# State-space layer and mixture of experts on eight cores: y summed in channel form, routing wait filled otherwise, side work re-sorted

## The edit

- TensorE sums y with the identity as the stationary operand and the products as moving operand of 256 columns, into yacc by channel and half of the tokens. The copies of y and its transposes back are gone; VectorE multiplies yacc by the gate directly. The projection's result stands in banks 4 and 5.
- The last state is scanned and weighed in two halves of the tokens, behind the weighing of the state before.
- The scores are split in three bf16 parts by ScalarE and GpSimd while VectorE finds the top two; one product with the mask follows, in place of five steps (ROUTE_STEPS 20 to 16).
- One shared up product goes ahead of the wait for the routing, half of one shared down product ahead of the first expert's weight broadcast; relu and square of the shared expert run by part.
- Fills: UNIT_FILL 3 to 0, LAST_FILL (6, 4, 0) to (2, 0, 0), the two for y gone, two less at the start.
- Near inputs: TensorE 7 to 9, VectorE 6 to 3, GpSimd 3 to 4. Own inputs: six on TensorE as before, other states. Which states' C products GpSimd makes is changed.
- Expert weights are loaded at units 4, 5, 9 and 16 in place of ahead of unit 0 and at 0, 1 and 8. The side work is placed anew on all engines; the copies "ut" of chunk 1 and "br" of chunks 2 and 3 move from VectorE to ScalarE, and "bt" of chunk 2 stays there.

```diff
-PE_INPUT = {'near': (4, 6, 9, 11, 12, 13, 14), 'far': (0, 5, 7, 9, 10, 12, 13, 15), 'own': (2, 3, 9, 12, 13, 14)}
-DVE_INPUT = {'near': (0, 1, 3, 5, 10, 15), 'far': (3, 4), 'own': ()}
-DIAG_ACT = {'near': (13, 14), 'far': (0,), 'own': (2, 3, 9)}
+PE_INPUT = {'near': (3, 4, 5, 6, 9, 10, 12, 13, 14), 'far': (0, 5, 7, 9, 10, 12, 13, 15), 'own': (1, 2, 3, 6, 8, 14)}
+DVE_INPUT = {'near': (0, 1, 15), 'far': (3, 4), 'own': ()}
+DIAG_ACT = {'near': (10, 13), 'far': (0,), 'own': (2, 3, 6)}
 ACT_AHEAD = 1
-POOL_C = (2, 3, 10, 12)
+POOL_C = (0, 5, 11, 13)
 DIAG_AHEAD = 2
 C_AHEAD, SUM_LAG, WEIGH_LAG, POOL_LAG = 0, 3, 1, 3
 
-START_FILL, OWN_FILL, UNIT_FILL = 18, 8, 3
-LAST_FILL = (6, 4, 0)
-CHAIN_FILL = {"y": 2, "gated": 0, "xn2": 6, "second": 2, "route": 5}
+START_FILL, OWN_FILL, UNIT_FILL = 18, 8, 0
+LAST_FILL = (2, 0, 0)
+CHAIN_FILL = {"gated": 0, "xn2": 6, "second": 2, "route": 5}
 BATCHES = ((0, 0, 4), (1, 0, 1), (1, 1, 4), (2, 0, 4), (3, 0, 4))
 HEAD = 1
 PE_CONV = ((0, 1), (1, 1), (2, 1), (3, 0), (3, 1))
...
     "pe": {
-        0: [("fill", 0, 2), ("turn", 0, 0), ("bias", 0, 0), ("fill", 0, 4), ("head", 1, 0), ("conv", 0, 1), ("turn", 1, 0),
-            ("br", 0, 0), ("z", 0, 0), ("z", 0, 1), ("turn", 2, 0)],
-        1: [("conv", 1, 1)],
-        3: [("bt", 0, 0), ("ut", 0, 0), ("z", 1, 0)],
-        4: [("conv", 2, 1)],
+        0: [("turn", 0, 0), ("fill", 0, 0), ("bias", 0, 0), ("head", 1, 0), ("fill", 0, 4), ("conv", 0, 1), ("turn", 1, 0),
+            ("z", 0, 0), ("z", 0, 1)],
+        1: [("br", 0, 0), ("turn", 2, 0), ("conv", 1, 1)],
+        2: [("bt", 0, 0), ("ut", 0, 0), ("z", 1, 0)],
+        3: [("conv", 2, 1)],
         6: [("z", 1, 1)],
-        7: [("br", 1, 0)],
-        9: [("bt", 1, 0)],
-        11: [("ut", 1, 0)],
-        12: [("z", 2, 0), ("z", 2, 1)],
-        14: [("br", 2, 0), ("ut", 2, 0)],
-        15: [("bt", 2, 0)],
-        17: [("turn", 3, 0)],
-        21: [("conv", 3, 0), ("conv", 3, 1), ("gate", 3, 0)],
-        22: [("gate", 3, 1)],
-        24: [("z", 3, 0)],
-        30: [("z", 3, 1)],
-        32: [("br", 3, 0)],
-        36: [("bt", 3, 0)],
+        9: [("br", 1, 0), ("ut", 1, 0)],
+        11: [("bt", 1, 0), ("z", 2, 0)],
+        13: [("z", 2, 1)],
+        14: [("br", 2, 0), ("bt", 2, 0), ("ut", 2, 0)],
+        15: [("turn", 3, 0)],
+        21: [("conv", 3, 0)],
+        22: [("conv", 3, 1)],
+        24: [("gate", 3, 0)],
+        25: [("gate", 3, 1), ("z", 3, 0)],
+        29: [("z", 3, 1)],
+        33: [("br", 3, 0)],
+        39: [("bt", 3, 0)],
         45: [("ut", 3, 0)],
     },
...
     "dve": {
-        0: [("stats", 0, 0), ("shift", 0, 0), ("norm", 0, 1), ("stats", 1, 0), ("shift", 1, 0), ("norm", 1, 0), ("bias", 0, 0),
-            ("stats", 2, 0), ("head", 1, 0), ("shift", 2, 0), ("conv", 0, 0), ("stats", 3, 0), ("norm", 1, 1), ("br", 0, 0),
-            ("delta", 0, 0), ("R", 0, 0), ("delta", 0, 1), ("shift", 3, 0), ("R", 0, 1), ("conv", 1, 0)],
+        0: [("stats", 0, 0), ("stats", 1, 0), ("shift", 0, 0), ("bias", 0, 0), ("shift", 1, 0), ("norm", 0, 1), ("norm", 1, 0),
+            ("stats", 2, 0), ("head", 1, 0), ("conv", 0, 0), ("shift", 2, 0), ("norm", 1, 1), ("stats", 3, 0), ("delta", 0, 0),
+            ("R", 0, 0), ("shift", 3, 0), ("br", 0, 0), ("delta", 0, 1), ("R", 0, 1), ("conv", 1, 0)],
         1: [("conv", 2, 0), ("ut", 0, 0)],
-        5: [("delta", 1, 0)],
+        3: [("delta", 1, 0), ("R", 1, 0)],
         6: [("stats", 4, 0), ("delta", 1, 1)],
-        8: [("bt", 1, 0)],
-        9: [("R", 1, 0)],
-        10: [("ut", 1, 0)],
-        11: [("R", 1, 1), ("const", 0, 0), ("delta", 2, 0)],
-        12: [("halo", 3, 0), ("shift", 4, 0)],
-        13: [("R", 2, 0), ("delta", 2, 1), ("R", 2, 1), ("norm", 3, 0), ("br", 2, 0)],
-        14: [("ut", 2, 0)],
-        29: [("delta", 3, 0), ("delta", 3, 1)],
-        32: [("br", 3, 0)],
-        35: [("bt", 3, 0)],
+        8: [("shift", 4, 0)],
+        10: [("bt", 1, 0), ("halo", 3, 0), ("const", 0, 0)],
+        11: [("R", 1, 1)],
+        13: [("delta", 2, 0), ("delta", 2, 1)],
+        14: [("R", 2, 0), ("R", 2, 1), ("norm", 3, 0), ("ut", 2, 0)],
+        30: [("delta", 3, 0), ("delta", 3, 1)],
+        42: [("bt", 3, 0)],
     },
     "pool": {
-        0: [("experts", 0, 1), ("u", 0, 0)],
-        1: [("experts", 0, 2), ("u", 0, 1)],
-        8: [("experts", 0, 3), ("u", 1, 0)],
+        1: [("u", 0, 0), ("u", 0, 1)],
+        4: [("experts", 0, 0), ("u", 1, 0)],
+        5: [("experts", 0, 1)],
+        9: [("experts", 0, 2)],
         11: [("u", 1, 1)],
-        12: [("u", 2, 0)],
-        16: [("u", 2, 1)],
-        35: [("u", 3, 0)],
-        37: [("u", 3, 1), ("rest", 3, 0)],
-        41: [("rest", 3, 1)],
+        16: [("experts", 0, 3), ("u", 2, 0)],
+        18: [("u", 2, 1)],
+        35: [("u", 3, 0), ("u", 3, 1), ("rest", 3, 0)],
+        47: [("rest", 3, 1)],
     },
 }
 
...
-        yacc = work.rearrange("p i (k d) -> p (i k) d", d=D)
+        yacc = work.rearrange("p j (h t) -> p j h t", h=DH)
         turned = wk[:, 2:4].rearrange("p j (h t) -> p j h t", h=DH)
 
         last_up = (wk[:, 0:HM - 1, 0:CH // 2], slot[1][:, :, 0:CH // 2])
         last_rest = (wk[:, HM - 1, 0:CH // 2], wk[:, HM, 0:CH // 2])
-        oacc = slot[0].rearrange("p i (k d) -> p (i k) d", d=D)
+        attn = slot[0].rearrange("p i (k d) -> p (i k) d", d=D)
+        oacc = attn
         shared_banks = slot[1]
 
 
...
-            load_experts(0)
             made = 0
             for q, (part, n, h) in enumerate(units):
                 for step, c, i in STEPS["pool"].get(q, ()):
@@ -669,6 +669,15 @@
             for n in range(N - POOL_LAG, N):
                 if n in POOL_C:
                     weigh(n)
+
+            pool.wait_ge(route_step, 2)
+            pool.wait_ge(score_split, 1)
+            g.tensor_tensor(score_parts[:, :, 1, :], scores[:], score_parts[:, :, 0, :], ALU.subtract).then_inc(score_split, 1)
+            g.tensor_tensor(rem1[:], scores[:], score_parts[:, :, 0, :], ALU.subtract).then_inc(score_split, 1)
+            pool.wait_ge(score_split, 3)
+            g.tensor_tensor(rem2[:], rem1[:], score_parts[:, :, 1, :], ALU.subtract).then_inc(score_split, 1)
+            pool.wait_ge(score_split, 4)
+            g.tensor_copy(score_parts[:, :, 2, :], rem2[:]).then_inc(score_split, 1)
 
 
         @block.scalar
...
-            act.wait_ge(y_summed, N)
-            s.copy(ysb[:, 0:2], yacc[:, 0:2]).then_inc(y_copied, 1)
             for j in range(2):
                 two = slice(2 * j, 2 * j + 2)
                 act.wait_ge(stats2, 4 * (j + 1))
@@ -882,16 +889,19 @@
             s.copy(xn2T[:, :, 0:2 * P], turned[:, 0]).then_inc(xn2_copied, 1)
             act.wait_ge(score_mm, 1)
             s.activation(score_e[:], wk[:, 0, 0:KT * E].rearrange("p (k e) -> p k e", e=E), ACT.Exp, scale=-1.0).then_inc(score_exp, 1)
+            act.wait_ge(route_step, 2)
+            s.copy(score_parts[:, :, 0, :], scores[:]).then_inc(score_split, 1)
             act.wait_ge(sh_up_mm, 1)
             s.activation(shr[:, HM - 1, :], wk[:, 1, :], ACT.Relu).then_inc(sh_relu, 1)
             act.wait_ge(sh_relu, 1)
             s.activation(shr[:, HM - 1, :], shr[:, HM - 1, :], ACT.Square).then_inc(sh_squared, 1)
             act.wait_ge(sw_turned, 1)
             s.copy(swT3[:], wk[0:3 * E, 0, 0:CH // 2].bitcast(BF16)).then_inc(sw_copied, 1)
-            act.wait_ge(sh_up_mm, HM)
-            s.activation(shr[:, 0:HM - 1, :], shared_banks, ACT.Relu).then_inc(sh_relu, 1)
-            act.wait_ge(sh_relu, 2)
-            s.activation(shr[:, 0:HM - 1, :], shr[:, 0:HM - 1, :], ACT.Square).then_inc(sh_squared, 1)
+            for j in range(HM - 1):
+                act.wait_ge(sh_up_mm, j + 2)
+                s.activation(shr[:, j, :], shared_banks[:, j], ACT.Relu).then_inc(sh_relu, 1)
+                act.wait_ge(sh_relu, j + 2)
+                s.activation(shr[:, j, :], shr[:, j, :], ACT.Square).then_inc(sh_squared, 1)
             for e in range(E):
                 if e >= 2:
                     act.wait_ge(squared, e - 1)
...
-            def scan(n):
+            def scan(n, part=slice(0, CH)):
                 q = FIRST_OWN + n
-                wait_operands(q)
                 dec, inp = operands(q)
-                if n >= H_RING:
-                    dve.wait_ge(*weighted(n - H_RING))
+                if part.start == 0:
+                    wait_operands(q)
+                    if n >= H_RING:
+                        dve.wait_ge(*weighted(n - H_RING))
+                else:
+                    dve.wait_ge(half_scanned, 1)
                 for h in range(DH):
-                    last = v.tensor_tensor_scan(hb[:, n % H_RING, h, :], both(dec)[:, h], both(inp)[:, h],
-                                                h_first[:, h, n:n + 1], ALU.mult, ALU.add)
-                last.then_inc(used, 1)
-
-            def weigh(n):
```

(130 more changed lines are left out.)

## What the kernel has to compute

```python
# attn part, on layernorm(x): xc = silu(conv4(x)); delta = softplus(xc @ Wd.T + bd)
# Bm = xc @ Wb.T; Cm = xc @ Wc.T; A = -exp(log_a)   (16 states)
def step(h, inputs):
    dt, bt, ct, xt_ = inputs
    decay = jnp.exp(A[None] * dt[:, :, None])
    inp = dt[:, :, None] * xt_[:, :, None] * bt[:, None, :]
    h = decay * h + inp
    y = jnp.einsum('bdn,bn->bd', h, ct)
    return (h, y)
gate = jax.nn.sigmoid(jnp.einsum('bld,ed->ble', x, Wg) + bg)
return jnp.einsum('bld,ed->ble', y * gate, Wo) + bo
...
# ffn part, on layernorm(x1)
scores = jax.nn.sigmoid((xf @ gate_w.T).astype(jnp.float32))
_, sel = jax.lax.top_k(scores + expert_bias, TOP_K)
# each chosen expert: square(relu(score * x @ w_up)) @ w_down in bf16
hs = jnp.square(jax.nn.relu(xf @ shared_w_up.T))
shared_out = hs @ shared_w_down.T
out = combined.reshape(-1, TOP_K, dim).sum(axis=1) + shared_out
```

## Where the time went without the edit

| what | value |
|---|---|
| median of 3 runs | 254.32 us (254.24 to 254.67) |
| the profiled execution's own time | 254.67 us |
| its span on the slowest core (6) | 252.9 us |
| spans of all cores | 249.0 to 252.9 us |
| mean granted TensorE clock, cores 0 to 7 | 0.932 to 0.952 |
| busy share: PE, DVE, ACT, POOL | 83%, 76%, 59%, 40% |
| chain that ended last: PE, DVE, issue, POOL | 47%, 21%, 13%, 9% |

### One profiled run, no edit

One profiled execution on the slowest core, in us unless ns is written; L12 is line 12 of the kernel. 1 busy time (PEld: TensorE's weight loads), 2 busy tenths in 40 slices (PEclk: granted clock), 3 DMA queues, 4 the chain that ended last, 5 costly groups with the idle time before them and its releaser, 6 DMA issues.

```text
span 252.9 us, 3402 instructions; the slowest of 8 cores (249.0 to 252.9 us)
## 1 busy us (share of the span) xinstructions
PE 209.8 (83%) x1139; PEld 137.8 (54%) x1149; DVE 192.8 (76%) x348; ACT 149.3 (59%) x229; POOL 100.6 (40%) x70
## 2 busy tenths in 40 slices
PE   8588555797879559999989989487897999899994
PEld 3233122354627258457789857256685765456563
DVE  3773629959896955999978999999999766254673
ACT  2544678799839077999899993472702033253452
POOL 1130520638302129509999984978252000000000
PEclk9959959689979998999999999979999999999999
DMA  5879394055400056233363221040000000000002
GB/s 135 283 93 137 66 200 97 10 124 80 97 0 4 10 154 252 94 89 138 104 167 101 84 86 41 0 114 13 0 3 0 0 0 3 1 0 0 4 0 83
DMA packets 8257, 18.11 MB, mean 72 GB/s; under 512 B 1072, under 2 KB 3632, under 8 KB 8112
## 3 DMA queue, kind: packets, MB, share of 16 engines
q1 hardware_dynamic: 6656, 14.47, 19.1%
q0 software_dynamic: 1152, 3.15, 8.2%
q10 hardware_dynamic: 432, 0.29, 0.5%
HBM read 20.26 MB, written 0.79 MB: 83 GB/s over the span
## 4 chain that ended last, share of the span: by engine, by line
PE 47%; DVE 21%; issue 13%; POOL 9%; ACT 4%; DMA 3%; DVEq 0%; SPq 0%; POOLq 0%; ACTq 0%
PE banks L1395 8%; POOL ring L636 7%; PE banks L1315 6%; PE banks L1325 5%; DVE xin L1118 5%; PE banks L1563 4%; PE banks L1555 4%; PE banks L1421 4%; PE banks L1428 3%; DVE xn L1131 3%; PE banks L1273 3%; PE banks L1517 2%; DVE ring L1107 2%; DVE ring L1104 2%; DMA xin<-x 2%
## 5 line engine op out<-in xcount | busy, mean ns | idle before, releaser
L1395 PE MATMUL banks<-diag,uT 128*128 128x128 f32 x464 | 57.1, 280 | 7.1 <-ACT diag L830 2.9
L1395 PEld LDWEIGHTS banks<-diag,uT 128*128 128x128 f32 x464 | 55.0, 195 | 11.9 <-issue 7.3
L1107 DVE SCALAR_TENSOR_TENSOR ring<-banks,ring 128x1024 f32<-128x1024 f32 x32 | 38.0, 1219 | 6.1 <-PE banks L1395 4.7
L636 POOL TENSOR_TENSOR ring<-u,Bb 128x1024 f32<-128x1024 f32 x12 | 28.1, 2365 | 17.3 <-DMA Bb<-bc_far 17.3
L1428 PE MATMUL banks<-still 128*128 128x512 bf16 x98 | 28.7, 421 | 1.4 <-DVE still L912 1.1
L854 ACT ACTIVATE banks<-delta_own,negA 128x512 f32<-128x512 f32 x20 | 13.0, 680 | 23.2 <-DVE xin L1118 23.2
L1104 DVE SCALAR_TENSOR_TENSOR ring<-banks,ring 128x512 f32<-128x512 f32 x32 | 20.6, 684 | 7.2 <-PE banks L1395 4.6
L639 POOL TENSOR_TENSOR ring<-u_own,Bb 128x1024 f32<-128x1024 f32 x10 | 23.5, 2362 | 2.5 <-issue 1.3
L1118 DVE TENSOR_TENSOR_SCAN xin<-banks,h_first,ring 128x512 f32<-128x512 f32 x20 | 24.3, 1265 | 0.0
L603 POOL TENSOR_TENSOR u<-delta,xc 128x512 f32<-128x512 f32 x6 | 8.7, 1445 | 29.9 <-DVE delta L975 29.9
L1325 PE MATMUL banks<-xc,wf 128*128 128x512 f32 x32 | 19.1, 725 | 0.0
(11 more groups left out here) (166 smaller groups left out, 351.9 us busy)
## 6 DMA issues: line engine op xcount, KB each, us to landing
Bb<-bc_far SPq DMA_DIRECT2D x8, 512.0 KB, 4.2
Bb<-bc_own SPq DMA_DIRECT2D x4, 512.0 KB, 3.7
wuT<-w_up POOLq DMA_DIRECT2D x4, 384.0 KB, 7.4
wdT<-w_down POOLq DMA_DIRECT2D x4, 384.0 KB, 9.8
Bb<-bc_near SPq DMA_DIRECT2D x3, 512.0 KB, 6.9
xpT<-w_tail SPq DMA_DIRECT2D x1, 1032.0 KB, 6.9
xin<-x SPq DMA_DIRECT2D x2, 512.0 KB, 8.9
Cb<-bc_own SPq DMA_DIRECT2D x4, 256.0 KB, 5.6
```

Of the source, the lines that this page charges most:

```text
L636: g.tensor_tensor(sum_in_sbuf(q), u[:, h, a:b], row, ALU.mult).then_inc(input_pool, 1)
L1107: last = v.scalar_tensor_tensor(out=drop, in0=keep, scalar=1.0, in1=drop, op0=ALU.mult, op1=ALU.mult, accum_out=acc[:, 1, h, n:n + 1])
L1395: last = t.matmul(sum_in_psum(q)[:, col:col + P], uT[:, a // P + k, i * P:(i + 1) * P], diag[:, d % DIAGS, k * P:(k + 1) * P], start=True, ...
```

## Forecast, written ahead of the run

DVE bounds the own-chunk stage, PE the chain behind it, and neither is full in the near units. Savings of 2.4 + 0.9 + 0.8 = 4.1 us give 250.2 us, within 247.3 and 253.7.

## On the chip

Faster: a run takes 2.4% less time than it did.

The kernel after takes 248.9 us (median of 5 runs, 245.97 to 249.28) against 254.5 us (254.24 to 255.66): ratio 0.976, 95% interval 0.973 to 0.979, so 5.6 us less. The profiled execution is the shortest of the five (245.97 us), so stretches read from it come out some 3 us better in sum than the median; the other four have no trace.

What follows compares the result with a forecast made beforehand.

Steps and rivals of the forecast that it cites:

- the moved inputs: Near units: some 6 us off DVE, two products to PE at 1.9 us each, one to GpSimd; net 0.8 us saved.
- The turn of y: Between last y sums and output projection: channel form lets the projection start at about 200.1 instead of 202.50, 2.4 us saved.
- The own stage: Own-chunk stage before the tail: stays bound by DVE, with or without its fills; 0 us gained.
- The routing wait: PE's idle 1.0 us before the transposes of the shares: a shared product moved ahead and the score split win 0.9 us.
- The rival path: Added 3.8 us of matmuls fall on PE's near-unit chain, clock falls to 0.82 as own stage ends: 256.8 us; slower 0.11.
- own stage and tail together: Own-chunk stage through y's turn and the routing wait: 3.3 us saved in the tail, 0 in the own stage.

## Review

### Why the prediction was right in its total and wrong in its steps

**The main cause.** Most of the gain lies in the near units, where three inputs went from VectorE to TensorE and GpSimd. The tail of the change (y in channel form, the routing wait) with the own stage's tables, on the rest of the kernel before, took 252.6 us; the whole change takes 248.9. So everything ahead of the own stage brought 3.7 of the 5.6 us. With the near inputs alone put back in the new kernel it took 257.3 us, slower than the 254.6 us of the kernel before beside it. With inputs and expert loads both put back it took 253.3 us; with the loads alone put back about 251 (two executions, 249.86 and 251.76). By the traces the new makers shorten the near units from 54.8 to 49.0 us with early loads (of which the far units, at 52.8 in place of 51.2 us, take 1.6 back), and from 58.6 to 49.2 with late ones.

**The step that failed most: the moved inputs at 0.8 us.** The prediction counted 6 us off VectorE and 3.8 onto TensorE, and netted them to 0.8, since neither engine was over 85% busy. Both counts were fair: with early loads, the near units hold 45.5 us of VectorE's work with the old makers and 40.0 with the new (medians of the cores). The netting was wrong. VectorE's idle time there hardly changed (9.3 and 9.0 us), so nearly all that it lost came off the stage, while TensorE took its added work in time that it had spent waiting. On core 4 it idled 12.6 of 54 us, 8.3 of it for three kinds of short work of VectorE (delta, and two copies), queued in order behind inputs of 1.2 us. With the inputs away, those waits shrank to 2.3 us; over the eight cores such waits went from 8.1 to 3.6 us (medians). In time the moved inputs brought about 2.4 us with early loads (253.2 and 250.8 us without the executions at a lower clock; an estimate, as only two stand behind the second).

**A term that the prediction did not have: when the expert weights are loaded.** The new kernel loads them later. Put early again in the new kernel, they made the near units start at 38.8 us in place of 37.0: the 64 KB write whose result the first row of B is read from landed after 7.2 us in place of 1.6, so the row was asked for at 31.90 us in place of 26.53. That edit had three experts' weights on their way at the start, where the kernel before had two and waited for the first row on one core of eight, so what the new placing gained over the old one by itself stays open. In the kernel before, with nothing else changed, the late loads lost 6.5 us (261.3 us): loads and row loads of B met, a row landed after 14.1 us in place of 5.3 at most (core 0), and GpSimd, which works in order, stood with it. In the new kernel, too, the late loads lose with the old makers (257.3 us against 253.3), while with the new makers they gain about 2 (248.9 against about 251): there five row loads are issued in place of six, and GpSimd waits for none of them, though the slowest lands after up to 12.4 us.

**The turn of y: predicted 2.4 us, measured 0.8.** The copies and transposes did go, but from the last product to the projection it takes 1.66 us and not the 0.7 forecast, against 3.16 before. The prediction let the last y sum cost nothing. It takes 1.13 us on TensorE ahead of the projection, as a plain fp32 matmul of 256 columns shows as two instructions in the trace, and a state's sum costs 1.89 us in place of 1.04. Of the 1.50 us saved there, the halved scans take 0.33 back (2 times 1.39 in place of 2.45 us), and a wait of VectorE for TensorE another 0.33. The own stage went from 55.2 to 54.4 us. With y put back in token form in the new kernel the own stage took 56.3 us, 1.9 more than with the channel form and 1.1 more than in the kernel before.

**The own stage, forecast to stay bound by VectorE and to gain nothing, with or without its fills.** True of the kernel after, but only with its new tables. With the new tail on the front and the tables of before it took 258.4 us, and the own stage 58.8 us: an input and a dear y sum made 3.7 us a state on TensorE in the last states. New tables for that stage (three inputs at earlier states, other C products on GpSimd) gave back 4.4 us of it. Nothing in the prediction priced this.

**The routing wait: predicted 0.9 us, measured 1.1.** From the projection to the first expert matmul it takes 18.7 us in place of 19.8. The mechanism was right: the idle 1.0 us before the transposes of the shares is gone. The wait has turned round: the shares are ready at 207.31 us and TensorE comes to them only at 208.65, after its shared product and five fills.

**The rival path, slower at 256.8.** It let the added matmuls fall on TensorE's chain and the clock fall without the fills. It did not come. The 3.8 us of matmuls fell into TensorE's waits. The clock stayed at 1.00 from 155 to 195 us without the fills, with the channel sums and TensorE busy 7.08 to 9.40 us of each 10 (core 0). With y in token form and no fills the clock did fall, to 0.67 from 175 to 185 us. The Trainium skill (TensorE: Matmul & The Clock Gate, Part 4: PE-mode transpose) says that transposes do not count as busy for the clock the way matmuls do. The traces agree with it but do not prove it, for TensorE also was less busy with them (7.19 against 8.36 us of 10 in this stretch, 5.25 against 7.08 in the one before).

The predicted 250.2 lies 1.3 us above the measured 248.9 and inside its range in part by luck, since two errors went opposite ways: 1.4 us too much for own stage and tail together (3.3 forecast, 1.8 to 1.9 measured), 2.9 too little for what lies ahead of them (0.8 forecast, 3.7 measured).

What stays open: the order of the side work by itself. The new order with old makers and early loads took 253.3 us (ratio 0.992 to 0.999), the old one with the same tail 252.6 (0.991 to 0.995); no gain shows, though its near units start 1.0 us earlier. Nor is it shown why four of the five runs of the kernel after lie 3 us above the profiled one; the mean clock of their slowest cores is 0.950 to 0.957, that of the profiled one 0.970. Two traces of kernels with one and the same front (the kernel after, and the one with y in token form) differ by 2.3 us in the far units, 52.1 and 54.4, so at least that much can come and go there without any edit.

### What to carry to other kernels

Where no engine is full, do not net the work moved between two engines. Look at what each waits for, and price a moved instruction by the short work behind it in its engine's queue that another engine waits for. A change that makes one stage's work dearer on one engine (here the y sums) has to be judged together with the tables that spread that engine's other work; the change alone can lose what both together win (here the tail alone: 258.4 us, with its tables 252.6). A background load is not free because it is off the chain: ask which small transfer it will run beside, and who waits in order behind that transfer.

### What the runs showed of the hardware that was not expected

- An fp32 matmul that adds 1,024 columns in four instructions of the code shows as eight in the trace and takes 1.89 us; as eight transposes it shows as eight and takes 1.04 us, both at clock 1.00 (with 1.02 us of weight loads in the second).
- The slowest row load of B (256 or 512 KB) landed after 11.0 to 14.7 us on the eight cores with the expert loads beside the near units, and after 5.1 to 10.1 us in the kernel before. A 64 KB write took 6.5 to 7.5 us behind six expert loads and 1.6 to 1.7 us without them.
- The granted clock of the own stage stayed 1.00 at 7.08 us busy of 10 with plain matmuls. It was 0.67 at 7.19 us busy of 10 with transposes among them, but behind a stretch of 5.25 us busy of 10 at a clock of 0.75.
